# Four layers on eight cores: a new order for GpSimd's weight splits, the key masking and the attention loop

### What does this kernel compute?

```python
# layer 0: conditioned RMS norm, up (2048 wide), val * gelu(gate), quantised, down, residual
h = x * (scale[:, None, :] * rsqrt(mean(x * x) + 1e-6));  val, gate = split(h @ up_w.T)
x = x + act_quant(val * gelu(gate)) @ weight_quant(down_w).T
# layer 1: attention (16 heads of 16) and SwiGLU (1024 wide), each behind a conditioned RMS norm
x = x + a_alpha * attention(gamma * rmsnorm(x) + beta, W_q, W_k, W_v, W_o)
n = gamma2 * rmsnorm(x) + beta2
x = x + f_alpha * (silu(n @ gate_w.T) * (n @ hidden_w.T) @ out_w.T + out_b)
# layer 2: layer norm + tanh(cond @ lin_w.T + lin_b)
# layer 3: an adapter whose two 128 x 256 matrices are generated for each sequence
Wd_b = Wd + 0.1 * (cond @ Wdd.T + bdd);  Wu_b = Wu + 0.1 * (cond @ Wdu.T + bdu)
x = x + relu(x @ Wd_b.T + bd) @ Wu_b.T + bu
```

### What was edited?

- The cleared products ahead of the first real ones become 15 and 3, from 8 and 6.
- GpSimd's subtractions for the second half of the up weights are done in two pieces a quarter, each with its own wait.
- SyncE issues chunk 3 to 5 of the generator each ahead of a feed-forward load, not behind it.
- ScalarE writes the two masked copies of the keys from PSUM; before, it wrote one raw copy and VectorE masked it.
- GpSimd's six feed-forward splits start at another semaphore and stand together ahead of the root of stage C's first block.
- In step 3 of the loop TensorE turns and attends ahead of the queries and values of the second block, in step 6 ahead of the output projection; ScalarE takes the turned probabilities of step 2 ahead of step 3's exponent; VectorE's third `attend` goes behind the conditioning. Some banks of PSUM change places for this.

```diff
-WARM_UP = (8, 6)
+WARM_UP = (15, 3)
...
-        c_y = [bank_s, bank_u1]
+        c_y = [bank_s, bank_o]
...
-        d_out = [[bank_o, bank_u0], [bank_p, bank_s]]
+        d_out = [[bank_u1, bank_u0], [bank_p, bank_s]]
...
+                load_hyper(3)
                 load_ffn(0)
-                load_hyper(3)
+                load_hyper(4)
                 load_ffn(1)
-                load_hyper(4)
+                load_hyper(5)
                 load_ffn(2)
-                load_hyper(5)
                 store_chunks(0)
...
                 def split_up(q):
-                    pool.wait_ge(up_hi_made, DC * (q + 1))
-                    pool.tensor_tensor(wa_lo[:, q].rearrange("p c f -> p (c f)"), slot_of(q // 2)[:, (q % 2) * 1024:(q % 2 + 1) * 1024],
-                                       wa_hi[:, q].rearrange("p c f -> p (c f)").bitcast(F32), ALU.subtract).then_inc(up_lo_pool, 1)
+                    for c in range(DC):
+                        pool.wait_ge(up_hi_made, DC * q + c + 1)
+                        pool.tensor_tensor(wa_lo[:, q, c], up_in(q, c), wa_hi[:, q, c].bitcast(F32), ALU.subtract).then_inc(up_lo_pool, 1)
...
-                pool.wait_ge(km_made, 2 * BLOCKS)
+                pool.wait_ge(n_h_made, BLOCKS)
                 for i in range(3):
-                    if i == 2:
-                        rsqrt_c(0)
                     for half in range(2):
...
+                rsqrt_c(0)
...
-                def keys_raw(g):
+                def keys_out(g):
                     act.wait_ge(k_done, g + 1)
-                    wait(act, km_made, 2 * g)
-                    act.activation(k_raw[:, :], proj_bank(g, KEY)[:, :], ACT.Identity).then_inc(k_raw_made, 1)
+                    for j in range(2):
+                        act.activation(km[g][:, j].rearrange("p a b -> p (a b)"), proj_bank(g, KEY)[:, :], ACT.Identity,
+                                       scale=mask[:, 2 + j:3 + j]).then_inc(km_made, 1)
...
+                    if b == 3:
+                        turned_out(2)
                     exponent(b)
...
-                    if b >= 1:
+                    if b >= 1 and b != 3:
                         turned_out(b - 1)
...
-                def keys_out(g):
-
-                    dve.wait_ge(k_raw_made, g + 1)
-                    for j in range(2):
-                        dve.tensor_scalar(km[g][:, j].rearrange("p a b -> p (a b)"), k_raw[:, :],
-                                          mask[:, 2 + j:3 + j], None, ALU.mult).then_inc(km_made, 1)
...
                 normalise("C", 0)
-                attend(2)
                 condition("C", 0)
                 condition_low(0)
+                attend(2)
...
-                            pe.wait_ge(on_made, PAIRS)
+                            pe.wait_ge(on_made, PAIRS - 1)
...
-                    if b == 3:
-                        queries(1)
-                    if b == 6:
-                        b_out(0)
                     if b >= 1:
                         turn_probs(b - 1)
                     if b == 2:
                         b_turn(1)
-                    if b == 3:
-                        values(1)
                     if b >= 2:
                         attend(b - 2)
+                    if b == 3:
+                        queries(1)
+                        values(1)
+                    if b == 6:
+                        b_out(0)
                     hyper(HYPER_AT_B[b])
```

More of the change, by code:

```diff
@@ L164, in build @@
             [(n, [P, FC, BT], F32R) for n in ("act_hi", "act_lo")])
-        (q0, prob, prob_t, k_raw), (silu, act_f, x_t, x_b, result, down) = shared(
+        (q0, prob, prob_t), (silu, act_f, x_t, x_b, result, down) = shared(
             "attn_pad",
             [("q0", [P, DC * BS, 2, L], F32)]
-            + [(n, [P, 2, 512], F32) for n in ("prob", "prob_t")] + [("k_raw", [P, 512], F32)],
+            + [(n, [P, 2, 512], F32) for n in ("prob", "prob_t")],
             [(n, [P, 2, BT], F32) for n in ("silu", "act_f")]
@@ L243, in build @@
             sem("b_" + n) for n in ("k_done", "q_done", "v_done", "km_made", "q_made", "v_made"))
-        k_raw_made = sem("b_k_raw_made")
         score_done, max_done, shift_done, exp_done, p_turned, pt_made, pv_done = (
@@ L305, in load_hyper @@
                     elif before == UP_23:
-                        sp.wait_ge(up_lo_pool, 2)
+                        sp.wait_ge(up_lo_pool, 2 * DC)
                     elif before == DOWN:
@@ L620, in squares_b @@
                     squares(2 * g, sq_made)
-                keys_raw(0)
+                keys_out(0)
                 hyper_out(3)
@@ L630, in _ @@
                     if b == 3:
-                        keys_raw(1)
+                        keys_out(1)
                     if b == 7:
                         squares_b(0)
+                    if b == 3:
+                        turned_out(2)
                     exponent(b)
@@ L908, in last_squares @@
                                              op0=ALU.mult, op1=ALU.add, accum_out=sumsq[:, t:t + 1]).then_inc(sq_last, 1)
-                dve.wait_ge(small_ld, 16)
-                keys_out(0)
                 a_residual(2)
@@ L919, in _ @@
                         condition("B", 1)
-                    if b == 3:
-                        keys_out(1)
                     if b == 0:
@@ L1057, in up @@
                             pe.wait_ge(a_lo_pool, t)
-                    if t == 0 and q >= 2:
-                        pe.wait_ge(up_lo_pool, q - 1)
                     wait(pe, prod_done, n - 2)
@@ L1063, in up @@
                             pe.wait_ge(up_lo_dve, DC * q + c + 1)
+                        if t == 0 and q >= 2:
+                            pe.wait_ge(up_lo_pool, DC * (q - 2) + c + 1)
                         ins = three_pass(pe, a_u[n % 3][:, :], (a_hi[:, t, c], a_lo[:, t, c]),
@@ L1136, in values @@
                 def values(g):
-                    pe.wait_ge(k_raw_made, g + 1)
+                    pe.wait_ge(km_made, 2 * (g + 1))
                     for s in range(BS):
```

### What did one profiled run look like?

One profiled execution on the slowest core, in us unless ns is written; L12 is line 12 of the kernel. 1 busy time (PEld: TensorE's weight loads), 2 busy tenths in 40 slices (PEclk: granted clock), 3 DMA queues, 4 the chain that ended last, 5 costly groups with the idle time before them and its releaser, 6 DMA issues.

```text
span 151.6 us, 3018 instructions; the slowest of 8 cores (147.9 to 151.6 us)
## 1 busy us (share of the span) xinstructions
PE 131.0 (86%) x1164; PEld 97.6 (64%) x1164; DVE 87.1 (57%) x176; ACT 80.5 (53%) x163; POOL 53.1 (35%) x65
## 2 busy tenths in 40 slices
PE   6399899989989979999879741999999989997963
PEld 2158568658556835685466322977979889995652
DVE  0067765798792476247675995162465496742520
ACT  3069665983489778667864641235243333333342
POOL 3024963000200020049900940033061159998200
PEclk9959999999999999999999997589999999999999
DMA  3998999999999999999899980003004790000012
GB/s 59 200 341 277 223 402 311 318 305 361 326 318 346 340 344 313 324 300 357 317 308 345 299 324 9 4 8 62 0 6 69 204 348 11 0 0 0 4 69 71
DMA packets 9071, 31.16 MB, mean 206 GB/s; under 512 B 1312, under 2 KB 4128, under 8 KB 6368
## 3 DMA queue, kind: packets, MB, share of 16 engines
q1 hardware_dynamic: 8768, 30.44, 63.7%
q10 hardware_dynamic: 288, 0.52, 1.6%
HBM read 28.34 MB, written 2.62 MB: 204 GB/s over the span
## 4 chain that ended last, share of the span: by engine, by line
PE 50%; DVE 17%; DMA 15%; ACT 7%; issue 4%; POOL 3%; POOLq 1%; ACTq 0%; DVEq 0%; SPq 0%
DMA ring<-w_hyper 10%; DMA ring<-w_up 5%; PE bank_pair L74 5%; PE bank_pair L76 4%; PE bank_pair L75 4%; PE bank_h L1090 4%; DVE recip L884 3%; DVE xn L775 3%; PE bank_g L1205 2%; PE bank_p L75 2%; PE bank_p L74 2%; PE bank_p L76 2%; PE bank_u L74 2%; PE bank_u L76 2%; PE bank_u L75 2%
## 5 line engine op out<-in xcount | busy, mean ns | idle before, releaser
L441 POOL TENSOR_TENSOR act_lo<-act_f,act_hi 128x256 fp32r<-128x256 f32 x16 | 11.8, 738 | 27.2 <-ACT act_hi L666 27.2
L1090 PE MATMUL bank_h<-ring,small 128*32 128x512 f32 x128 | 16.9, 601 | 1.0 <-DMA ring<-w_hyper 1.0
L435 POOL TENSOR_TENSOR wc_lo<-wc_raw,wc_hi 128x1024 fp32r<-128x1024 f32 x6 | 14.1, 2380 | 10.6 <-DVE km L867 10.6
L386 POOL TENSOR_SCALAR mean_sq<-sumsq 128x2 f32<-128x2 f32 x6 | 1.2, 195 | 38.6 <-ACT xn L474 38.1
L74 PE MATMUL bank_pair<-h_hi,wc_hi 128*128 128x256 f32 x32 | 10.0, 311 | 3.8 <-ACT h_hi L529 3.6
L666 ACT ACTIVATE act_hi<-act_f 128x256 fp32r<-128x256 f32 x16 | 6.7, 418 | 8.9 <-DVE act_f L947 8.9
L74 PEld LDWEIGHTS bank_pair<-h_hi,wc_hi 128*128 128x128 f32 x32 | 6.5, 204 | 5.0 <-ACT h_hi L529 3.7
L74 PE MATMUL bank_p<-h_hi,wc_hi 128*128 128x256 f32 x32 | 9.7, 304 | 0.0
L947 DVE TENSOR_TENSOR act_f<-bank_pair,silu 128x256 f32<-128x256 f32 x8 | 3.4, 424 | 10.9 <-ACT silu L657 10.8
L75 PE MATMUL bank_p<-h_lo,wc_hi 128*128 128x256 f32 x32 | 9.5, 296 | 0.0
L75 PE MATMUL bank_pair<-h_lo,wc_hi 128*128 128x256 f32 x32 | 9.5, 295 | 0.0
(11 more groups left out here) (209 smaller groups left out, 392.8 us busy)
## 6 DMA issues: line engine op xcount, KB each, us to landing
ring<-w_hyper SPq DMA_DIRECT2D x16, 1024.0 KB, 13.3
wc_raw<-w_ffn SPq DMA_DIRECT2D x3, 1024.0 KB, 12.9
ring<-w_up SPq DMA_DIRECT2D x3, 512.0 KB, 10.0
ring<-w_down SPq DMA_DIRECT2D x1, 1024.0 KB, 15.5
wb<-w_attn SPq DMA_DIRECT2D x1, 1024.0 KB, 18.6
adapter_weights<-hy_out SPq DMA_DIRECT2D x16, 64.0 KB, 9.5
adapter_weights<-hy_more SPq DMA_DIRECT2D x16, 64.0 KB, 3.8
wd<-adapter_weights SPq DMA_DIRECT2D x2, 512.0 KB, 6.0
```

Of the source, the lines that this page charges most:

```text
L435: pool.tensor_tensor(wc_lo[:, i, cols], wc_raw[:, i, cols], wc_hi[:, i, cols].bitcast(F32), ALU.subtract).then_inc(ffn_lo_made, 1)
L441: pool.tensor_tensor(act_lo[:, m], act_f[:, m % 2], act_hi[:, m].bitcast(F32), ALU.subtract).then_inc(act_lo_made, 1)
L1090: ins = pe.matmul(bank_h[32 * j:32 * (j + 1), :], cond2[:, :], slot_of(HYPER_PIECE[k])[:, j * 512:(j + 1) * 512], start=True, stop=True)
```

### What were the times without the change?

| | us |
|---|---|
| time, median of 3 runs (lowest to highest) | 153.49 (153.34 to 153.59) |
| the profiled execution's own time | 153.38 |
| its span on the slowest core (cores: 147.9 to 151.6) | 151.6 |
| busy: TensorE matmuls | 131.0 (86%) |
| busy: VectorE | 87.1 (57%) |
| busy: ScalarE | 80.5 (53%) |
| busy: GpSimd | 53.1 (35%) |

### What was predicted before the run?

The chain from attention loop to first feed-forward product, on TensorE, VectorE and ScalarE in turn, was taken to bound the kernel. Waits of 1.37 and 1.33 us go, 2.7 us together, the rest near zero: 150.8 us, between 149.2 and 152.5.

### Faster or slower?

The edit saved 3.0% of the run time.

| | before | after |
|---|---|---|
| time of single executions, us | 152.94, 153.34, 153.49, 153.59 | 148.32, 149.02 |
| ratio, with its 95% interval | 1 | 0.9696 [0.9641, 0.975] |
| span of the profiled execution, slowest core (all cores) | 151.6 (147.9 to 151.6) | 147.2 (142.0 to 147.2) |

Two more executions after are left out of the ratio: in one of 161.29 us the four cores of one die ran at a granted clock of 0.82 to 0.84, and in one of 151.47 us core 2 alone took 149.7 us, at a clock like that of the others. The ratio is 4.7 us off 153.42 (3.8 to 5.5), from two executions after. The mean span of the eight cores, which does not hang on the core that came last, supports it: 149.4 to 150.1 us in six executions before, and 144.7, 145.3 and 145.6 us after (the last is the execution of 151.47 us), none of them with a die at such a clock, on average 4.6 us less.

A forecast was written before the change was run, and what follows sets the result against it.

The forecast's parts named there:

- GpSimd's splits and VectorE's normalising products collide: Stage C's first block: the normalising pair, slowed beside GpSimd's last splits, falls from 4.78 to about 0.6 us.
- The split of those 2.7 us: Before stage C: TensorE's 1.37 us wait for the pair goes; moving the third pair's reciprocal back saves another 1.33 us.
- The rest comes out near zero: All beyond the 2.7 us on the path: the change's other gains and costs come out near zero.
- The loop's order: Attention loop: TensorE waits a little for the turned probabilities in step 3, and step 6 gives that back.
- GpSimd's up splits in pieces and the earlier generator loads: Early: pieces save TensorE about a microsecond, earlier load removes a 1.03 us wait; the next chunk takes most back.
- Masking the keys on ScalarE: Masking from PSUM costs ScalarE one more pass of about 0.6 us per block.
- The way to a slower time: Load put first, issued at 33.05 us: queue may run dry, about 1 MB less in flight, 3.3 us, giving 154.1 us.

### Why the time fell by more than forecast

The forecast was 150.8 us, a gain of 2.7 us, in a range from 149.2. Measured was a ratio of 0.9696 [0.9641, 0.975], a gain of 4.7 us to about 148.8 us, below the range. The main cause was forecast rightly; two further gains were not forecast.

- **GpSimd's splits and VectorE's normalising products collide: right.** Before, the two products that make stage C's first normalised block took 4.78 us, beside two splits of 4.72 us that had begun 0.09 us ahead of them; after, they take 0.60 us with no split beside them. With nothing changed in the old kernel but the root taken behind all six splits, the stretch from the first turn back to stage C's first product fell from 12.82 to 10.09 us on all cores, all that the whole change gives there; with the root put back between the splits of the new kernel it rose to 11.53 us. These 2.7 us are the main cause of the faster kernel.
- **The split of those 2.7 us into 1.37 us of TensorE's wait and 1.33 us from the third attend moved back: wrong in the second half.** The third attend (VectorE's division for the third pair) stood in the way only because the slow pair had pushed it there. With the root's move alone it was over 0.66 us before TensorE turned the block, so its own move was not needed. Both delays were real and both went, so the sum came out right, but one edit, the root's, removes both.
- **"The rest comes out near zero": the step that failed.** It hid 1.6 us, two terms of 0.8 us as the mean of the cores: the loop's order and TensorE's clock. What else it held did come out near zero in sum.
- **The loop's order was sized at about nothing and gave 0.96 us.** It was taken to cost TensorE a wait in step 3 and to give that back in step 6. On a core that waits for no chunk, step 3 did cost 0.26 us (chunk 6 to chunk 7: 8.40 to 8.66 us), but step 5 gave 0.63 (3.43 to 2.80) and step 6 0.63 (5.37 to 4.74). Step 5 was missed: VectorE's first reciprocal now runs 3.5 us earlier, in time that VectorE had spent idle, and not ahead of step 4's maximum, on which step 5's scores wait. With the old order put back in the new kernel the loop took 30.41 us in place of 29.45 and the time had a ratio of 0.9808 [0.9769, 0.9848]. Waits for generator chunks take some of it back: they made the loop's mean 0.31 us longer than that of a core without a wait before, and 0.49 us after.
- **TensorE's clock was left out of the forecast, and gave 0.8 us.** TensorE idles ahead of stage C; in that stretch, or shortly behind it, its granted clock falls to the 1.2 GHz level on most cores, and stage C's first products run at it. Before, after a wait of 1.37 us and an idle stretch of 3.63 us, three of eight cores ran these products low for some 6.7 us, and stages C and D took 55.0 to 55.2 us there. After the change, with 2.35 us idle, no core ran low longer than some 3.6 us (54.1 us at most), and two did not fall at all (52.4 us). With products added in that idle time no core fell, and all took 52.4 to 52.6 us. The gain showed as well with the root's move alone (53.47 us on average, 53.58 after the whole change, 54.38 before), and it was gone (54.37 us) with the root put back between the splits of the new kernel, where the 1.37 us of waiting came back and the idle stretch stayed at 2.35. So it belongs to the main cause: the wait ahead of the turn costs a second time, in stage C.
- **GpSimd's up splits in pieces and the earlier generator loads: about nothing in sum, as forecast.** A microsecond was expected early, to be mostly lost again. On the mean of the cores TensorE began the third quarter of the first up product 0.85 us earlier (14.98 us; 15.83 before), the first generator chunk 0.53 us earlier (27.17; 27.70) and the first scores 0.12 us earlier (49.12; 49.24). Before, TensorE waited 0.35 to 1.29 us for GpSimd ahead of that quarter on all eight cores; after, at most 0.22 us, on two. The earlier load took the wait away at chunk 5 (1.03 to 1.20 us on three cores before) and made one at chunk 6 (0.06 to 1.09 us on five cores after). The longer run of cleared products was in no run by itself: the granted clock fell for 3.4 us between 7 and 15 us on three cores before and on none after.
- **Masking the keys on ScalarE: taken as one more pass of ScalarE, and it reached TensorE.** The queries stand behind the two masked copies in ScalarE's list, and TensorE waits 0.44 us for them ahead of the first scores, on all eight cores after and on none before; from generator chunk 3 to the first scores it takes 4.75 us on each core, and took 4.35 before. That is 0.4 of the 0.7 us gained early and lost again. It is read from the timelines: no run undid the masking alone. In the loop it changed nothing: with the old order the loop is as long with it (30.41 us) as without (30.42).
- **The way to a slower time, an empty load queue at 33 us, did not come:** the load was issued at 32.63 us, and the DMA engines were busy for 0.95 of the time from 30 to 34 us (0.98 before).

### What carries over to other kernels?

When a short VectorE instruction takes as long as the GpSimd work beside it, look at what released them both: here the root that let VectorE start stood in GpSimd's list just ahead of two more splits, so they started together by design. Put the small result that another engine waits for behind the long work, if that work is over before the result's input is there (here 2.81 us before, with the root's move alone), or put the long work behind the consumer. And price an order by the engine that it unblocks, step by step, an idle stretch of TensorE by the products that follow it too, and a pass moved to another engine by what stands behind it in that engine's list.

### What did the runs show of the hardware?

- GpSimd is not slowed by the collision and VectorE is held for all of it: before, two splits took 4.72 us with the normalising pair beside them (2.36 and 2.40; 2.37 for one alone), and the pair 4.78 us in place of 0.61 (2.42 and 2.44 us in place of 0.34 and 0.35). The Trainium skill, "SBUF — State Buffer", section "Who interferes with whom", says that such an operation (`tensor_scalar`) can contend with GpSimd when its operands let it enter a two-port mode, and that whoever issues first gets the shared ports for the whole instruction while the other is blocked; the trace agrees, with GpSimd first at 84.20 us and VectorE at 84.29, though no row shows the mode. VectorE's maximum of scores in PSUM took 0.69 us beside a split, as without one.
- At the same idle time of 2.35 us ahead of stage C, TensorE's granted clock fell to 0.50 on six of eight cores of the kernel after, on four within that time and on two only 0.1 and 0.5 us after the products had begun, and it stayed at 1.00 on the other two. The products then ran low for 2.9 to 3.6 us (before, on three cores, for 6.7 to 6.9), so that stages C and D took some 52.4, 54 or 55 us. The Trainium skill, "TensorE: Matmul & The Clock Gate", section "What's actually happening", says "the default state is throttled, and activity releases the throttle"; the windows agree, from 0.50 at the first products to 1.00 after 4 us of them in the kernel after.
